# Layer 1 of a two-layer graph kernel: an adjacency row sent as one packet instead of two

## The chip, the cores and the metric

One core of one Trainium2 chip runs the whole program. The metric is device time in microseconds (us) of that core, the median of the runs. A profiled execution of the same program gives the trace from which the rows below are read.

## The reference, cut to what matters

There are 5000 nodes with 128 features. A layer takes `h = max(layernorm(x), 0)` and adds the layer's output to `x`. Only layer 1 is touched by the change:

```python
h = jnp.maximum(_layernorm(x, axis=-1), 0.0)
adj = A * (y @ y.T)                  # A: 5000 x 5000 of 0 and 1, float32; y: one-hot, 16 classes
row_l1 = jnp.maximum(jnp.sum(jnp.abs(adj), axis=1, keepdims=True), 1e-12)
x = x + 0.9 * ((adj / row_l1) @ h) + 0.1 * h0
```

Layer 2 is an attention over the same adjacency `A` (a softmax over the neighbours of each node); it reads the adjacency from a mask that layer 1 leaves behind.

## The kernel before, in words

The adjacency has 5000 rows. Layer 1 works on 40 units of 125 rows each, and four units make a group. A unit's rows lie on 125 partitions of `abuf`, one of five slots, as 5000 elements of 8-bit floats; three further partitions hold a code of the classes. The load turns float32 into the 8-bit type on the way, so a row is 20000 bytes where it is read and 5000 where it is written. GpSimd issues it (L354).

For each unit there are five octets. In an octet TensorE does a fill (L451: eight small products of 128 columns of `abuf` each, into two PSUM banks), ScalarE turns the result into the mask (L634), VectorE makes 0 and 1 of it (L941), and three octets later TensorE adds the products with `h` (L467). The order is written out in `SEQ`: for the first two units the octets alternate, from unit 2 on the five octets of a unit follow each other. A fill takes the columns from left to right: octets 0 and 1 need columns 0 to 2003 (`CUT` is 2004), octets 2 to 4 the others.

Before, `load(u, piece)` sends a unit in two pieces, the columns up to `CUT` and the rest, and each piece in two transfers, rows 0 to 111 and rows 112 to 124 (`WIDE` is 112). So a unit is four transfers. Each slot has two semaphores, and TensorE waits for the first piece at octet 0 and for the second at octet 2. A slot is loaded anew when the last fill of the unit that held it is done (`blk_v`), so up to five units are under way.

Other work around it:

- At the start `h` is built in ten parts. VectorE normalises a part (L828), ScalarE makes its high half and its full value (L592, L596), and GpSimd the low half (`low_h`, L368). GpSimd's loads of units 2 to 4 stand between calls of `low_h`, that of unit 5 behind the last.
- SP has a queue of its own on the same DMA engines. For each group it loads a part of `h0` (L266, 256 KB), once VectorE has added the part before it; for each of the first five groups it also sends the group's mask out to DRAM (L289, the spill, 2500 KB). VectorE waits for `h0` in the middle of its work on the next group (`add_h0`).
- GpSimd adds the two halves of a group's sums (L361) between loads.

Of the kernel before, what the change touches and what calls it, by code (L numbers as in the profile page):

```python
# [42 lines left out]
N = 5000  # L43
# [9 lines left out]
HALF = GROUPS // 2  # L53
UNITS = GROUPS * T
SLOTS = 5
PITCH = N + 8
CUT = 2 * 2 * GR + 4
KS = 8
# [55 lines left out]
def graph_layers(nc, x, adj, h0, y, w, a1, a2, out, spill, f1_dram):  # L114
    with ExitStack() as ctx:
# [3 lines left out]
        def sem(name):  # L119
            return ctx.enter_context(nc.semaphore(name))  # L120
# [17 lines left out]
        def at(lo, n, dt=F32):  # L138
            v = arena[:, lo:lo + n]
            return v if dt == F32 else v.bitcast(dt)  # L140
# [7 lines left out]

        abuf = at(10360, SLOTS * PITCH // 4, F8).rearrange("p (s c) -> p s c", s=SLOTS)
        beyond = at(10360, SLOTS * PITCH // 4).rearrange("p (s c) -> p s c", s=SLOTS)[:, :, N // 4:PITCH // 4]  # L150
        gbuf = at(16620, 1024, F8).rearrange("p (s k c) -> p s k c", s=4, k=KS)
# [54 lines left out]
        stats_set, var_set, std_set = sem("stats_set"), sem("var_set"), sem("std_set")  # L206
        za_set, za_split, h_set = sem("za_set"), sem("za_split"), sem("h_set")
        h0_in, h0_added = sem("h0_in"), sem("h0_added")
        adj_in = [[sem(f"adj_in{i}_{j}") for j in range(2)] for i in range(SLOTS)]
        x_pad, ones_set, pads_set = sem("x_pad"), sem("ones_set"), sem("pads_set")  # L210
        code8_set, none_left, diag_set = sem("code8_set"), sem("none_left"), sem("diag_set")
        blk_v = sem("blk_v")
# [114 lines left out]
        @block.gpsimd  # L327
        def _(pool):
            nc.gpsimd.memset(ident[:], 0.0).then_inc(pool_step, 1)
            nc.gpsimd.memset(diag, 0.0).then_inc(pool_step, 1)  # L330
            nc.gpsimd.memset(beyond, 0.0).then_inc(pads_set, 1)
            nc.gpsimd.memset(const[:, 0:1], EPS).then_inc(const_set, 1)
            nc.gpsimd.memset(const[:, 3:4], 1.0).then_inc(const_set, 1)
            bits = ctab.rearrange("p m (d c b a) -> p m d c b a", d=2, c=2, b=2)
            for i, sign in enumerate((1.0, -1.0)):
                nc.gpsimd.memset(bits[:, 0, :, :, :, i].rearrange("p d c b -> p (d c b)"), 2.0 * sign
                                 ).then_inc(ctab_set, 1)
                for d in range(2):
                    nc.gpsimd.memset(bits[:, 1, d, :, i, :], (2.0 - d) * sign).then_inc(ctab_set, 1)
                    nc.gpsimd.memset(bits[:, 2, d, i, :, :].rearrange("p b a -> p (b a)"),  # L340
                                     (1.0 + d) * sign).then_inc(ctab_set, 1)
            pool.wait_ge(pool_step, 2)
            nc.gpsimd.affine_select(out=ident[:], in_=ident[:], compare_op=ALU.not_equal, fill=1.0,
                                    base=0, pattern=[[-1, P]], channel_multiplier=1).then_inc(ident_set, 1)
            nc.gpsimd.affine_select(out=diag, in_=diag, compare_op=ALU.not_equal, fill=EDGE,
                                    base=0, pattern=[[-1, RB]], channel_multiplier=1).then_inc(diag_set, 1)

            def load(u, piece):

                if u >= SLOTS and piece == 0:  # L350
                    pool.wait_ge(blk_v, LAST[u - SLOTS] + 1)
                c0, c1 = ((0, CUT), (CUT, N))[piece]
                for lo, hi in ((0, WIDE), (WIDE, RB)):
                    pool.dma_start(abuf[lo:hi, u % SLOTS, c0:c1], adj[u * RB + lo:u * RB + hi, c0:c1]  # L354
                                   ).then_inc(adj_in[u % SLOTS][piece], 16)

            def add_parts(p):

                pool.wait_ge(staged, (p + 1) * T)
                v = sums[p % 2]  # L360
                nc.gpsimd.tensor_tensor(v[:, :, 0:F], v[:, :, 0:F], v[:, :, F1:F + F1], ALU.add  # L361
                                        ).then_inc(summed_a, 1)

            def low_h(c):

                pool.wait_ge(za_split, 2 * c + 2)
                hg = hm[:, c * T:(c + 1) * T]
                nc.gpsimd.tensor_tensor(hg[:, :, F1:F + F1], za[:, c % 2], hg[:, :, 0:F], ALU.subtract  # L368
                                        ).then_inc(h_set, 1)

            pool.wait_ge(x_in[GROUPS - 2], 16)
            for piece in range(2):
                for u in range(2):
                    load(u, piece)
            low_h(0)
            low_h(1)
            for u in range(2, SLOTS):
                load(u, 0)
                load(u, 1)
                low_h(2 * u - 2)  # L380
                low_h(2 * u - 1)
            low_h(8)
            low_h(9)
            for u in range(SLOTS, UNITS):
                load(u, 0)
                load(u, 1)
                if u % T == 0 and u // T >= 2:
                    add_parts(u // T - 2)
            add_parts(GROUPS - 2)
            add_parts(GROUPS - 1)  # L390

            for i in range(2):
                pool.wait_ge(pm_set, i + 1)
                nc.gpsimd.partition_all_reduce(gm[:, i:i + 1], pm[:, i:i + 1], P, RMAX).then_inc(gm_set, 1)

            pool.wait_ge(bw_set, 1)
            for c in range(GROUPS):
                if c:
                    pool.wait_ge(xm_set, c)
                nc.gpsimd.tensor_tensor(  # L400
                    zs[:, :, 1, :], wh[:, c * T:(c + 1) * T, 0:F1],
                    dwc[:, c * T:(c + 1) * T].unsqueeze(2).to_broadcast([P, T, F1]), ALU.mult
                    ).then_inc(zx_set, 1)

        @block.tensor
        def _(pe):
# [8 lines left out]
            def set_free(what):  # L415

                i = TURN_OF[what] - SETS
                if i < 0:
                    return
                kind, n = TURNS[i]  # L420
                if kind == "octet":
                    pe.wait_ge(mask_set, n + 1)
                elif kind == "rows":
                    pe.wait_ge(ht_set, n + 1)
                else:
                    pe.wait_ge(wh_out, n + 1)

            def banks_of(what):
                i = TURN_OF[what] % SETS
                return ps[:, 2 * i:2 * i + 2, :]  # L430

            def fill(s):

                u, o = SEQ[s]
                g, t = u // T, u % T
                if s == 0:
                    pe.wait_ge(codes_in, 16)
                    pe.wait_ge(pads_set, 1)
                    pe.wait_ge(pick_set, 1)
                if o == 0:  # L440
                    pe.wait_ge(adj_in[u % SLOTS][0], 32 * (u // SLOTS + 1))
                    if t == 0:
                        pe.wait_ge(pick_in[g % 2], 16 * (g // 2 + 1))
                if o == 2:
                    pe.wait_ge(adj_in[u % SLOTS][1], 32 * (u // SLOTS + 1))
                set_free(("octet", s))
                banks = banks_of(("octet", s))
                for i in range(KS):
                    k = o * KS + i
                    c = k // T * GR + k % T * RB  # L450
                    last = nc.tensor.matmul(banks[:, i // 4, i % 4 * RB:(i % 4 + 1) * RB],  # L451
                                            abuf[:, u % SLOTS, c:c + P], pick[:, g % 2, t * RB:(t + 1) * RB],
                                            start=True, stop=True)
                last.then_inc(blk_v, 1)
# [32 lines left out]
            for s in range(LEAD):  # L487
                fill(s)
            for s in range(STEPS):
                if s + LEAD < STEPS:  # L490
                    fill(s + LEAD)
                for what in extras(s):
                    set_free(what)
                    (transpose_h if what[0] == "rows" else project)(what[1], banks_of(what))
                add(s)
# [685 lines left out]
```

## Time and profile before

| | us |
|---|---|
| median of 3 runs | 749.6 |
| lowest, highest | 747.73, 750.24 |
| profiled execution | 746.52 |
| its span in the trace | 744.6 |
| TensorE (products) busy | 652.7 (88%) |
| VectorE busy | 611.5 (82%) |
| ScalarE busy | 569.5 (76%) |
| GpSimd busy | 149.2 (20%) |

The span is the time from the first to the last recorded instruction. TensorE's busy time counts pipelined products, so it is not its peak. Layer 1 ends at about 325 us of the span. All times in the rows are counted from the start of the span.

### The profile page before, as it was taken

To read this page: it belongs to the slowest core of one execution; us is meant where nothing else is said; L and a number is where in the kernel's file an instruction comes from. 1 tells how busy PE (TensorE), PEld (TensorE's weight loads), DVE (VectorE), ACT (ScalarE), POOL (GpSimd) and SP (SyncE) were. 2 spreads that over 40 slices of the span, in tenths; PEclk is the share of its full clock that TensorE was granted. 3 is DMA by queue.
4 is the path that set the end of the run, shared out by engine and by line. 5 is a ranking of instruction groups with operands and counts; after the bars stand their busy time and mean duration, and the time that the engine had idled before them with its cause. 6 is when DMAs were issued, how large, how long until landed. Compare 5 with 4: busy or idle time off the path is not lost.

```text
span 744.6 us, 17227 instructions
## 1 busy us (share of the span) xinstructions
PE 652.7 (88%) x6527; PEld 574.0 (77%) x6527; DVE 611.5 (82%) x1317; ACT 569.5 (76%) x772; POOL 149.2 (20%) x213
## 2 busy tenths in 40 slices
PE   0559999979999999952778999999999999999994
PEld 0449998869899999951556888888888888888883
DVE  7786676655766776765999999999999999999993
ACT  3477877757778778743887989797979797979794
POOL 3566445234352552001220000000000000000000
PEclk9999999999999999995999999999999999999998
DMA  8969999999999999401004040404060000000000
GB/s 178 104 75 177 142 215 212 119 212 114 216 109 112 109 107 111 55 27 43 1 1 153 2 152 0 152 0 152 0 207 0 14 0 14 0 14 0 14 7 21
DMA packets 36552, 62.19 MB, mean 84 GB/s; under 512 B 9676, under 2 KB 30078, under 8 KB 35218
## 3 DMA queue, kind: packets, MB, share of 16 engines
q0 software_dynamic: 12800, 25.01, 33.8%
q1 hardware_dynamic: 22678, 36.00, 14.0%
q8 instruction: 32, 0.52, 0.3%
q10 hardware_dynamic: 1020, 0.48, 0.3%
q14 instruction: 22, 0.18, 0.1%
HBM read 121.08 MB, written 15.40 MB: 183 GB/s over the span
## 4 chain that ended last, share of the span: by engine, by line
PE 70%; DMA 11%; DVE 10%; issue 4%; ACT 2%; POOL 1%; ACTq 0%; DVEq 0%
PE ps L529 42%; PE ps L467 17%; DMA arena<-in_adj_dram 9%; PE ps L451 9%; DVE arena L987 4%; DVE arena L828 2%; PE ps L483 1%; DMA arena<-class_code 1%; ACT arena L709 1%; DVE arena L941 1%; PE ps L476 1%; DMA class_code<-mask 1%; DVE arena L1000 1%; POOL arena L354 1%; DVE stage L804 1%
## 5 line engine op out<-in xcount | busy, mean ns | idle before, releaser
L529 PE MATMUL ps<-arena 128*128 128x258 f16 x3200 | 362.0, 273 | 27.0 <-DVE arena L1000 11.2
L529 PEld LDWEIGHTS ps<-arena 128*128 128x128 bf16 x3200 | 310.8, 98 | 78.2 <-issue 14.5
L987 DVE SCALAR_TENSOR_TENSOR arena<-arena,mask 128x500 bf16<-128x500 f32 x400 | 282.1, 746 | 0.1
L634 ACT ACTIVATE mask<-ps 128x1000 fp8e5<-128x1000 f32 x200 | 199.5, 1008 | 56.3 <-PE ps L451 54.7
L699 ACT ACTIVATE arena<-arena 128x1000 bf16<-128x1000 bf16 x200 | 198.6, 1037 | 35.2 <-PE ps L529 18.2
L467 PE MATMUL ps<-arena 128*128 128x257 f16 x1600 | 211.8, 275 | 12.2 <-POOL arena L368 7.7
L941 DVE TENSOR_SCALAR arena<-mask 128x1000 fp8e5<-128x1000 uint8 x200 | 138.0, 690 | 89.5 <-ACT mask L634 86.2
L467 PEld LDWEIGHTS ps<-arena 128*128 128x128 fp8e5 x1600 | 148.6, 98 | 31.0 <-POOL arena L368 10.9
L451 PE MATMUL ps<-arena 128*128 128x125 fp8e5 x1600 | 123.8, 222 | 13.5 <-DMA arena<-in_adj_dram 7.4
L354 POOL DMA_DIRECT2D arena<-in_adj_dram x160 | 110.2, 696 | 118.8 <-PE ps L451 100.8
L451 PEld LDWEIGHTS ps<-arena 128*128 128x128 fp8e5 x1600 | 107.4, 100 | 20.5 <-DMA arena<-in_adj_dram 8.8
L1000 DVE TENSOR_SCALAR arena<-arena 128x1000 bf16<-128x1000 bf16 x173 | 70.8, 410 | 9.7 <-PE ps L529 8.3
L692 ACT ACTIVATE arena<-arena 128x1000 bf16<-128x1000 bf16 x27 | 28.0, 1037 | 6.6 <-PE ps L529 5.9
L709 ACT ACTIVATE stage<-ps,arena 128x258 f32<-128x258 f32 x40 | 19.6, 489 | 15.6 <-PE ps L529 15.6
L695 ACT ACTIVATE arena<-arena,const 128x1000 bf16<-128x1000 bf16 x27 | 30.5, 1128 | 0.9
L828 DVE TENSOR_SCALAR arena<-xs,mv,inv 128x128 f32<-128x128 f32 x80 | 27.5, 397 | 0.1
L400 POOL TENSOR_TENSOR stage<-arena 128x516 f32<-128x516 f32 x10 | 12.1, 1211 | 39.5 <-DVE arena L1056 32.5
L709 ACT ACTIVATE arena<-ps,arena 128x258 f32<-128x258 f32 x40 | 19.7, 493 | 0.0
L1056 DVE TENSOR_TENSOR arena<-stage,arena 128x1032 f16<-128x1032 f32 x10 | 12.2, 1222 | 6.4 <-ACT arena L681 6.4
L609 ACT ACTIVATE inv<-mv,const 128x4 f32<-128x4 f32 x10 | 3.0, 298 | 16.2 <-DVE mv L888 16.2
L681 ACT CAST arena<-stage 128x1032 f16<-128x1032 f32 x10 | 10.6, 1064 | 6.1 <-POOL stage L400 5.9
L368 POOL TENSOR_TENSOR arena<-arena 128x512 f16<-128x512 f32 x10 | 11.8, 1181 | 16.2 <-ACT arena L596 16.1
(123 smaller groups left out, 268.4 us busy)
## 6 DMA issues: line engine op xcount, KB each, us to landing
arena<-in_adj_dram POOLq DMA_DIRECT2D x40, 327.7 KB, 22.2
mask_spill<-mask SPq DMA_DIRECT2D x5, 2500.0 KB, 13.5
mask<-mask_spill SPq DMA_DIRECT2D x5, 2500.0 KB, 9.6
arena<-in_adj_dram POOLq DMA_DIRECT2D x40, 219.2 KB, 20.0
arena<-f_row SPq DMA_DIRECT2D x10, 250.0 KB, 6.4
xs<-in_x_dram SPq DMA_DIRECT2D x9, 256.0 KB, 5.8
arena<-in_L_gnn_h_dram SPq DMA_DIRECT2D x9, 256.0 KB
out_dram<-xs SPq DMA_DIRECT2D x10, 224.0 KB
```

The lines of the kernel that those rows point to most:

```text
L354: pool.dma_start(abuf[lo:hi, u % SLOTS, c0:c1], adj[u * RB + lo:u * RB + hi, c0:c1]).then_inc(adj_in[u % SLOTS][piece], 16)
L451: last = nc.tensor.matmul(banks[:, i // 4, i % 4 * RB:(i % 4 + 1) * RB], abuf[:, u % SLOTS, c:c + P], pick[:, g % 2, t * RB:(t + 1) * RB], ...
L467: last = nc.tensor.matmul(acc_a[u % 2], gbuf[:, s % 4, i, :], hm[:, k, 0:F + F1], start=(k == 0), stop=(k == NT - 1))
L529: last = nc.tensor.matmul(acc_b[:, t, m, :], src[:, p % 4, j * GW + t * RB:j * GW + t * RB + P], xm[:, k, m].rearrange("p h c -> p (h c)") ...
L634: nc.scalar.activation(mask[:, g % HALF, o * KS:(o + 1) * KS, t * RB:(t + 1) * RB].rearrange("p (b k) c -> p b k c", b=2), banks_of(("octe ...
L695: nc.scalar.activation(mneg[:, p % 4, 0:2 * GW], mneg[:, p % 4, 0:2 * GW], ACT.Relu, bias=const[:, 3:4], scale=-1.0).then_inc(neg_step, 1)
L699: nc.scalar.activation(mpos[:, p % 4, 0:2 * GW], vbuf[:, p % 4, 0:2 * GW], ACT.Relu).then_inc(mp_set, 1)
L709: last = nc.scalar.activation(raw[m][:, t].rearrange("p h c -> p (h c)"), acc_b[:, t, m, :], ACT.Copy, scale=factor[:, dsn(g4 + t, 1)])
L828: last = nc.vector.tensor_scalar(dst[:, t, :], one(xs, k), mv[:, dsn(k, 1), 0], inv[:, dsn(k, 1)], ALU.subtract, ALU.mult)
L941: nc.vector.tensor_scalar(gbuf[:, s % 4, :, 0:RB], mask[:, g % HALF, o * KS:(o + 1) * KS, t * RB:(t + 1) * RB].bitcast(U8), 0.0, None, ALU ...
L987: last = nc.vector.scalar_tensor_tensor(vbuf[:, p % 4, j * GW:(j + 1) * GW], f1b[:, dsn(q % HALF * GW, GW)], nf2[:, k:k + 1], m, ALU.is_gt ...
L1000: nc.vector.tensor_scalar(mneg[:, p % 4, 0:2 * GW], vbuf[:, p % 4, 0:2 * GW], 12582912.0, 12582912.0, ALU.add, ALU.is_equal).then_inc(mn_s ...
```

## The change

From unit 2 on, `load` sends all 5000 columns of a row together: two transfers for each unit (rows 0 to 111, rows 112 to 124) instead of four. One semaphore for each slot is left, and TensorE waits for it at octet 0. Units 0 and 1 (`SPLIT` is 2) are still sent in two pieces; the second piece has a semaphore of its own, for which octet 2 of these units waits.

```diff
-        adj_in = [[sem(f"adj_in{i}_{j}") for j in range(2)] for i in range(SLOTS)]
+        adj_in = [sem(f"adj_in{i}") for i in range(SLOTS)]
+        adj_rest = [sem(f"adj_rest{u}") for u in range(SPLIT)]
...
-            def load(u, piece):
-
-                if u >= SLOTS and piece == 0:
+            def load(u, c0=0, c1=N, rest=None):
+
+                if u >= SLOTS:
                     pool.wait_ge(blk_v, LAST[u - SLOTS] + 1)
-                c0, c1 = ((0, CUT), (CUT, N))[piece]
                 for lo, hi in ((0, WIDE), (WIDE, RB)):
                     pool.dma_start(abuf[lo:hi, u % SLOTS, c0:c1], adj[u * RB + lo:u * RB + hi, c0:c1]
-                                   ).then_inc(adj_in[u % SLOTS][piece], 16)
+                                   ).then_inc(adj_in[u % SLOTS] if rest is None else rest, 16)
...
-            for piece in range(2):
-                for u in range(2):
-                    load(u, piece)
+            for u in range(SPLIT):
+                load(u, 0, CUT)
+            for u in range(SPLIT):
+                load(u, CUT, N, adj_rest[u])
             low_h(0)
             low_h(1)
-            for u in range(2, SLOTS):
-                load(u, 0)
-                load(u, 1)
+            for u in range(SPLIT, SLOTS):
+                load(u)
                 low_h(2 * u - 2)
                 low_h(2 * u - 1)
             low_h(8)
             low_h(9)
             for u in range(SLOTS, UNITS):
-                load(u, 0)
-                load(u, 1)
+                load(u)
                 if u % T == 0 and u // T >= 2:
                     add_parts(u // T - 2)
...
                 if o == 0:
-                    pe.wait_ge(adj_in[u % SLOTS][0], 32 * (u // SLOTS + 1))
+                    pe.wait_ge(adj_in[u % SLOTS], 32 * (u // SLOTS + 1))
                     if t == 0:
                         pe.wait_ge(pick_in[g % 2], 16 * (g // 2 + 1))
-                if o == 2:
-                    pe.wait_ge(adj_in[u % SLOTS][1], 32 * (u // SLOTS + 1))
+                if o == 2 and u < SPLIT:
+                    pe.wait_ge(adj_rest[u], 32)
```

## Rows read from the trace of the kernel before

**Rows 1.** The page: slices, queues (packets, MB, share), costliest groups, transfers (us to landing).

```profile
DMA  8969999999999999401004040404060000000000
...
q0 software_dynamic: 12800, 25.01, 33.8%
...
L354 POOL DMA_DIRECT2D arena<-in_adj_dram x160 | 110.2, 696 | 118.8 <-PE ps L451 100.8
...
mask_spill<-mask SPq DMA_DIRECT2D x5, 2500.0 KB, 13.5
```

**Rows 2.** Waits, all engines: us in total, times, longest.

```profile
POOL arena L354 <- PE ps L451: 100.8, 31, 9.4
...
PE ps L451 <- DMA arena<-in_adj_dram: 7.4, 3, 3.9
```

**Rows 3.** TensorE in order of time, 196 to 214 us: start, us, work, idle before.

```profile
201.19 0.61 PE L451 MATMUL ps<-arena 128*128 128x125 fp8e5 x8 [1.01 <-DMA arena<-in_adj_dram]
...
205.16 0.61 PE L451 MATMUL ps<-arena 128*128 128x125 fp8e5 x8
...
207.86 0.62 PE L451 MATMUL ps<-arena 128*128 128x125 fp8e5 x8
```

**Rows 4.** Line 354 from 175.3 to 178.3 us, the load of unit 23.

```profile
L354 POOL DMA_DIRECT2D arena<-in_adj_dram x4: 539/641/1092, 175.4 to 177.6; - x4
...
DMA to landing us min/median/max: 26.7/28.3/30.2
```

**Rows 5.** Transfer queues from 146 to 152 us: packets, MB, share of 16 engines.

```profile
q0 software_dynamic: 324, 0.64, 105.0%
```

**Rows 6.** Transfer queues from 136 to 142 us, h0 under way.

```profile
q0 software_dynamic: 303, 0.58, 94.1%
q1 hardware_dynamic: 302, 0.15, 11.6%
```

**Rows 7.** Transfer queues from 155 to 161 us, a spill under way.

```profile
q1 hardware_dynamic: 88, 1.74, 68.6%
q0 software_dynamic: 89, 0.21, 33.6%
q8 instruction: 1, 0.02, 1.0%
```

**Rows 8.** SP's issues in order of time, 50 to 260 us (L289 spill, L266 h0).

```profile
64.36 0.35 SPq L289 DMA_DIRECT2D mask_spill<-mask  x1
...
75.01 0.38 SPq L266 DMA_DIRECT2D arena<-in_L_gnn_h_dram  x1
...
130.73 0.38 SPq L266 DMA_DIRECT2D arena<-in_L_gnn_h_dram  x1
...
161.28 0.38 SPq L266 DMA_DIRECT2D arena<-in_L_gnn_h_dram  x1
...
194.83 0.38 SPq L266 DMA_DIRECT2D arena<-in_L_gnn_h_dram  x1
...
224.24 0.38 SPq L266 DMA_DIRECT2D arena<-in_L_gnn_h_dram  x1
252.10 0.38 SPq L266 DMA_DIRECT2D arena<-in_L_gnn_h_dram  x1
```

**Rows 9.** All engines in order of time, 39 to 48 us.

```profile
39.50 2.03 DVE L828 TENSOR_SCALAR arena<-xs,mv,inv 128x128 f32<-128x128 f32 x4
...
40.26 1.19 POOL L368 TENSOR_TENSOR arena<-arena 128x512 f16<-128x512 f32 x1 [3.24 <-ACT arena L596]
41.39 2.39 POOL L354 DMA_DIRECT2D arena<-in_adj_dram  x4
...
42.04 2.99 DVE L828 TENSOR_SCALAR arena<-xs,mv,inv 128x128 f32<-128x128 f32 x4
42.10 0.61 ACT L596 ACTIVATE arena<-arena 128x512 f32<-128x512 f32 x1
...
43.80 1.14 POOL L368 TENSOR_TENSOR arena<-arena 128x512 f16<-128x512 f32 x1
```

**Rows 10.** Chain that ended last, 30 to 56 us: start, us, what.

```profile
42.12 2.90 DVE arena L828 x4
```

More of the change, by code:

```diff
@@ L55 @@
 SLOTS = 5
+SPLIT = 2
 PITCH = N + 8
```

## The prediction

> **What bounds the kernel now.** I read the page first, then the waits, TensorE's order of time, the landings, and last the order in which the transfer queues share the engines. In the slices of the page the DMA row is full through the first two fifths of the span and falls when layer 1 ends [rows 1]. TensorE is nearly full there too, so two limits lie close together. The waits tell them apart: TensorE stands 7.4 us for the adjacency in three places, while GpSimd, which issues the adjacency, idles 100.8 us until a slot is free [rows 2]. From 146 to 152 us the adjacency queue alone fills the DMA engines, 105.0% by their recorded times [rows 5]: inside layer 1 it is the transfer engines, not the issue, that make TensorE late.
>
> The last place is the one that counts. The load of unit 23 issues its last transfer at 177.6 us and that lands 30.2 us later, at 207.8 [rows 4]. TensorE begins the first octet of unit 23 at 205.16 and the third at 207.86, right on that landing, since the first two octets need only columns 0 to 2003 [rows 3]. After it TensorE never waits for an adjacency row again (three waits in all, the last at 201.19 [rows 2, 3]). So the end of layer 1, and all that follows on TensorE, hangs on the landing of unit 23.
>
> What the waits cost together is seen in SP's issues of h0, one for each group of four units: undisturbed they are 27.86 us apart (224.24 to 252.10), but between 130.73 and 224.24 three groups take 93.51 instead of 83.58, so 9.9 us are lost [rows 8].
>
> **The whole-row wait.** The first octet now waits for the whole row, where only the third did. If unit 23 lands when it lands now, its first octet starts at 207.86 instead of 205.16: 2.70 us later, and everything behind it too [rows 3]. This is the cost of the change. Bounds: nothing, if the landing comes 2.7 us earlier; 2.70 at most, since two octets are all that is now done ahead.
>
> **The row as one packet.** A unit is now 320 packets of the software queue (12800 over 40 units [rows 1]): 250 pieces of rows and 70 short ones that tell of completion. With the queue full and no other traffic 324 of them go in 6 us, so a unit takes 6.00 x 320 / 324 = 5.93 us, which is 759 ns an engine for a row (x 16 / 125) [rows 5]. A packet of the changed kernel reads 20000 bytes, and the trace has packets of that size, the spills: 68.6% of 16 engines over 6 us for 88 packets, 748 ns each [rows 7]. The difference, 11 ns a row or 0.09 us a unit, I take as the gain. The units whose transfers run without a pause before unit 23 lands are 5 to 23, nineteen of them: 1.7 us. Bounds: nothing, if a row costs as before. At most 5.1: in the spill's stretch the recorded times add up to 103.2% of the engines, so a 20000-byte packet may hold an engine for 748 / 1.032 = 725 ns only, which is 5.66 us a unit and 0.27 less than now. I stay near the lower end, since 1.7 compares the two rows without a correction.
>
> The Trainium skill ("DMA: Bandwidth & Descriptors", Why small descriptors are slow) puts a fixed overhead of about 3 cycles on each packet inside the engine. At its 850 MHz and ten packets fewer an engine and unit, that is an estimate of 0.035 us a unit, 0.7 us over nineteen, and the sum below would be 1.0 us higher; no run here shows that overhead by itself.
>
> **The other queue.** SP's queue and the adjacency queue take turns packet by packet: 302 against 303 while h0 is under way [rows 6], 88 against 89 during a spill [rows 7], the short packets counted. After the change a unit is 160 packets, 125 rows and 35 short ones, so each turn of the adjacency is twice as long, and what SP moves slows down. h0 is 512 packets of 512 bytes: now 512 / 302 x 6 = 10.2 us; afterwards 512 adjacency turns, 3.2 units of 5.84 us, plus 1.2 us of its own (36.9 ns a packet [rows 6]) = 19.9. A spill is 128 packets: now 8.7 us, afterwards 0.8 unit (4.7) + 6.0 of its own = 10.7. A group needs both, 30.6 us, and they lie in one queue in order. Followed through: the first spill is issued at 64.36 and starts about 4.8 us later (13.5 to landing [rows 1] less 8.7), ends at 79.9; the h0 issued at 75.01 lies behind it. Adding 19.9 and 10.7 in turn, the h0 used last before 130.73 lands at 130.4, the next three at 161.0, 191.6 and 222.2, against their uses before 161.28, 194.83 and 224.24 [rows 8]. They come just in time; VectorE, which waits for h0 in order with its octets, should not stand. That is cover with a margin of some tenths, and the first rival is its end.
>
> The same delay helps the adjacency. Work is only moved between two queues of the same engines, and what SP's queue has not done when unit 23 lands is time that the adjacency had. Today the h0 issued at 194.83 is 80% done at 207.8 (from 199.6 on, 10.2 us), 1.0 us of engine time; afterwards the last spill is done at 202.3 and that h0 has had about a sixth of its time, 0.2 us. So unit 23 lands 0.8 us earlier. Bounds: nothing, and 2.0, if the last spill drags past that point by a third.
>
> **GpSimd.** Of 160 transfers 84 stay; the 76 removed are 53 us at the 696 ns of the page's row [rows 1]. Nearly all is hidden in the 100.8 us in which GpSimd waits for a free slot [rows 2], and an earlier issue behind a landing time of some 30 us brings nothing; without that cover a unit would cost 1.4 us. One place is not hidden. At the start h is built by a chain of VectorE, ScalarE and GpSimd. ScalarE is done at 42.71, but GpSimd issues four transfers from 41.39 to 43.78 and only then does its part of h, at 43.80. VectorE's normalising, which ends with GpSimd's operation each time, takes 2.99 us there and 2.03 the time before [rows 9]; it is on the chain of waits with all of its 2.90 us [rows 10]. Two transfers take half, to 42.6; GpSimd then starts on ScalarE's end, at 42.75, so 1.05 us is gained. The load of unit 5 stands behind this chain, so TensorE's start and the transfers both move by it, and so do the h0 times above. Bounds: nothing, if another engine holds the chain; 1.2, the two transfers.
>
> Removed waits of TensorE at octets 2, the new semaphores and the loads of units 0 and 1, which stay split, I cost at nothing: those two keep their pieces, and units 2 to 4 land long before TensorE has finished the slow start.
>
> **Sum.** +2.70 - 1.7 - 0.8 - 1.05 = -0.85 us. The profiled execution, 746.5 us (span 744.6), would become 745.7; it stands 3.1 under the median of the runs, 749.6, which becomes 748.8. What a measurement of this kernel can tell is about 0.3%, 2.2 us, so the forecast is no change.
>
> **Rivals.**
> - h0 comes late (slower). If the 4.8 us from issue to first packet are not hidden behind the spill but once fall between two transfers of SP, the h0 after it lands 4.8 us later; with the 1.05 from the start and the margins above VectorE is late, and TensorE's adds behind it, by about 4 us: 753.6. For it: margins of tenths, and one queue in order. Against: each h0 is issued some 10 us before the spill ahead of it ends. It decides once an h0 lands more than 3 us later than worked out.
> - A row costs what it did, and the queues stay as they are: +2.70 - 1.05 = +1.65, 751.3; without the gain at the start 752.3. The same comes out if a row of 5000 elements is still cut in two packets, so that the change does not do what it says.
> - A row costs 725 ns: 2.70 - 5.1 - 0.8 - 1.05 = -4.25, 745.3. For it: engines that overlap packets; against: the uncorrected rows.
> - All waiting goes: if every transfer held the engines for a fixed time besides its bytes, two fewer in a unit would free more than is missing. The most to gain is the 9.9 us lost and the 1.05: 738.7. [...] Against it: q0 alone fills 105.0% of the engines [rows 5], so nothing stands between transfers that are queued; the trace speaks against it, and it is left 4 in 100.
>
> **Chances.** The sum as worked out, 0.42; a row no cheaper, 0.18, of which a third ends beyond +0.3%; h0 late 0.18; a row of 725 ns 0.18; all waiting gone 0.04. Faster by over 0.3%: 0.18 + 0.04 = 0.22. Slower: 0.18 + 0.06 = 0.24. Within: 0.54. The range reaches from 745.3 to 753.6; the forecast's own is 747 to 751.
>
> **What would show it.** The software queue with about 6700 packets; a pure adjacency stretch at 5.84 us a unit; h0 under way for some 20 us; GpSimd's operation at 42.75; TensorE's waits moved from third octets to first ones, about as long together. Wrong would be: VectorE waiting for h0, a unit still at 5.93 or down to 5.66, or a last wait well before or behind unit 23.

## The result and the profile after

The changed kernel takes 758.0 us (median of 4 runs, 756.4 to 760.3) against 748.7 before (the median of four runs now): a ratio of 1.0139, 95% interval 1.0116 to 1.0161. It is slower by 9 to 10 us, where no change was forecast and the range ended at 753.6. The profiled execution took 756.7 us with a span of 754.7, 10.1 more than before.

The page of the changed kernel, with the lines that answer to [rows 1]: the DMA row of the slices, the queues (packets, MB, share of 16 engines), the chain that ended last by line, the costliest groups (busy, mean ns | idle before, releaser) and the transfers:

```profile
DMA  8979999999999999202002130404050000000000
...
q0 software_dynamic: 6720, 25.01, 32.6%
...
PE ps L529 42%; DMA arena<-in_L_gnn_h_dram 21%; PE ps L467 10%; PE ps L451 5%; DVE arena L987 4%; DVE arena L828 2%; DMA arena<-class_code 1%; ACT arena L709 1%; DVE arena L941 1%; PE ps L483 1%; DMA class_code<-mask 1%; DVE arena L1000 1%; DVE stage L804 1%; DVE xs L857 0%; ACT mask L634 0%
...
L355 POOL DMA_DIRECT2D arena<-in_adj_dram x84 | 61.9, 741 | 160.1 <-PE ps L451 149.0
...
L857 DVE SCALAR_TENSOR_TENSOR xs<-arena,xs 128x256 f32<-128x256 f32 x20 | 7.6, 421 | 23.5 <-DMA arena<-in_L_gnn_h_dram 23.4
...
mask_spill<-mask SPq DMA_DIRECT2D x5, 2500.0 KB, 27.9
```

The packets came out as worked out, 6720, and GpSimd's transfers too, 84. New is that the loading of h0 holds 21% of the chain that ended last. VectorE's addition of h0 (L857) waits 23.4 us for it, and a spill lands 27.9 us after its issue, where 13.5 were enough [rows 1].

The chain of the changed kernel from 70 to 240 us (start, us, what) is hardly anything but h0:

```profile
74.23 27.92 DMA arena<-in_L_gnn_h_dram
...
102.97 32.14 DMA arena<-in_L_gnn_h_dram
...
135.92 32.22 DMA arena<-in_L_gnn_h_dram
...
168.95 33.07 DMA arena<-in_L_gnn_h_dram
...
202.83 31.46 DMA arena<-in_L_gnn_h_dram
```

Each part is asked for as soon as the part before it is added, and takes 28 to 33 us to land, while a group of four units wants one each 27.86 us. A loop of issue, landing and addition has taken over the pace. VectorE in order of time, 130 to 140 us, and TensorE in order of time, 133 to 145 us (start, us, work, idle before):

```profile
135.13 0.76 DVE L857 SCALAR_TENSOR_TENSOR xs<-arena,xs 128x256 f32<-128x256 f32 x2 [5.77 <-DMA arena<-in_L_gnn_h_dram]
135.81 0.68 DVE L941 TENSOR_SCALAR arena<-mask 128x1000 fp8e5<-128x1000 uint8 x1
```

```profile
136.54 1.90 PE L467 MATMUL ps<-arena 128*128 128x257 f16 x8 [3.65 <-DVE arena L941]
```

VectorE stands 5.77 us for h0; the octet behind it on VectorE is late, and TensorE, which adds that octet, stands 3.65 us. SP's issues of the changed kernel, 70 to 300 us (L268 is h0, L291 the spill), answer to [rows 8]:

```profile
102.97 0.38 SPq L268 DMA_DIRECT2D arena<-in_L_gnn_h_dram  x1
118.46 0.33 SPq L291 DMA_DIRECT2D mask_spill<-mask  x1
135.92 0.38 SPq L268 DMA_DIRECT2D arena<-in_L_gnn_h_dram  x1
...
168.95 0.38 SPq L268 DMA_DIRECT2D arena<-in_L_gnn_h_dram  x1
...
202.83 0.38 SPq L268 DMA_DIRECT2D arena<-in_L_gnn_h_dram  x1
235.10 0.38 SPq L268 DMA_DIRECT2D arena<-in_L_gnn_h_dram  x1
261.42 0.38 SPq L268 DMA_DIRECT2D arena<-in_L_gnn_h_dram  x1
289.29 0.38 SPq L268 DMA_DIRECT2D arena<-in_L_gnn_h_dram  x1
```

From 102.97 to 235.10 four groups take 132.1 us, 33.0 each. The issue that stood at 224.24 before stands at 235.10, 10.9 later: the whole loss lies there. Behind the last spill the groups come back to 26.3 and 27.87, and the issue of 252.10 stands at 261.42, 9.3 later.

### The profile page after: what moved, and what is told of

It is laid out like the page before. It is cut to its first block, busy times and chain, and to the rows that moved or that the text cites. A ratio compares the mean times of both kernels' runs of the same rounds, so it can differ in the third digit from the quotient of the medians.

```text
span 754.7 us, 17113 instructions
## 1 busy us (share of the span) xinstructions
PE 658.0 (87%) x6527; PEld 577.3 (76%) x6527; DVE 609.6 (81%) x1317; ACT 569.5 (75%) x772; POOL 100.8 (13%) x137
## 3 DMA queue, kind: packets, MB, share of 16 engines
q0 software_dynamic: 6720, 25.01, 32.6%
## 4 chain that ended last, share of the span: by engine, by line
PE 58%; DMA 23%; DVE 11%; issue 5%; ACT 2%; POOL 1%; ACTq 0%; DVEq 0%
PE ps L529 42%; DMA arena<-in_L_gnn_h_dram 21%; PE ps L467 10%; PE ps L451 5%; DVE arena L987 4%; DVE arena L828 2%; DMA arena<-class_code 1%; ACT arena L709 1%; DVE arena L941 1%; PE ps L483 1%; DMA class_code<-mask 1%; DVE arena L1000 1%; DVE stage L804 1%; DVE xs L857 0%; ACT mask L634 0%
## 5 line engine op out<-in xcount | busy, mean ns | idle before, releaser
L467 PE MATMUL ps<-arena 128*128 128x257 f16 x1600 | 215.4, 278 | 24.4 <-DVE arena L941 18.7
L467 PEld LDWEIGHTS ps<-arena 128*128 128x128 fp8e5 x1600 | 150.0, 99 | 45.2 <-DVE arena L941 17.0
L451 PEld LDWEIGHTS ps<-arena 128*128 128x128 fp8e5 x1600 | 108.6, 100 | 12.5 <-DMA arena<-class_code 6.0
L355 POOL DMA_DIRECT2D arena<-in_adj_dram x84 | 61.9, 741 | 160.1 <-PE ps L451 149.0
L857 DVE SCALAR_TENSOR_TENSOR xs<-arena,xs 128x256 f32<-128x256 f32 x20 | 7.6, 421 | 23.5 <-DMA arena<-in_L_gnn_h_dram 23.4
## 6 DMA issues: line engine op xcount, KB each, us to landing
mask_spill<-mask SPq DMA_DIRECT2D x5, 2500.0 KB, 27.9
```

The costliest lines, as they stand in the source:

```text
L467: last = nc.tensor.matmul(acc_a[u % 2], gbuf[:, s % 4, i, :], hm[:, k, 0:F + F1], start=(k == 0), stop=(k == NT - 1))
```

## The experiments

Three theories were put against each other. Q: the long packets make SP's queue late, and h0 with it. W: the wait for whole rows stops TensorE. R: rows in long packets land later by themselves. Each ratio is to the kernel before, run beside it on the same chip; that one's medians were 746.8 to 747.2 us there.

**The whole-row wait alone.** The kernel before, with one more wait:

```diff
                 if o == 0:
                     pe.wait_ge(adj_in[u % SLOTS][0], 32 * (u // SLOTS + 1))
+                    if u >= 2:
+                        pe.wait_ge(adj_in[u % SLOTS][1], 32 * (u // SLOTS + 1))
```

> The kernel before (two pieces of a row, four transfers a unit), but TensorE waits at octet 0 of units 2 to 39 for both pieces: the whole-row wait alone. Theory Q (the queue): the loss of 9.3 us comes from SP's queue, whose h0 lands later than VectorE needs it because each turn of the adjacency is twice as long; here the packets are short, h0 stays under way for about 11 us, VectorE does not wait for it, and only the two octets show: 749 to 752 us against 748.7. Theory W (the wait): the loss is TensorE standing at octet 0 for whole rows; then this kernel is as slow as the changed one, 756 to 760.

Measured: 749.7 us against 747.1, ratio 1.0023 (1.0004 to 1.0042). The wait is worth 1.7 us (0.3 to 3.1), and W falls as the cause of the loss.

**Two buffers for h0.** The changed kernel; a part of h0 is asked for one group earlier:

```diff
-        h0buf = za[:, 1]
+        h0bufs = [za[:, 1], sb("h0b", [P, T, F])[:, :, :]]
...
-                load_tiles(h0buf, h0, g, h0_in)
+                for n in ((0, 1) if g == 0 else (g + 1,)):
+                    if n < GROUPS:
+                        load_tiles(h0bufs[n % 2], h0, n, h0_in[n % 2])
```

> The changed kernel with two buffers for h0 instead of one: each part of h0 is asked for one group earlier, so it may take 50 us instead of 28. Packets, transfers and TensorE's waits are those of the changed kernel. Theory Q: VectorE waits for h0 no more and the 9.3 us go; what is left is the forecast's own sum, 746 to 751 us. Theory W: 756 to 760, as now. A third theory R (the long packets make the adjacency itself land later): also 756 to 760, with TensorE waiting for the adjacency.

Measured: 755.4 us, ratio 1.0104 (1.0071 to 1.0137). VectorE no longer waits for h0, yet three quarters of the loss stay. TensorE in order of time, 119 to 200 us of this kernel, shows where:

```profile
123.67 1.00 PE L453 MATMUL ps<-arena 128*128 128x125 fp8e5 x8 [4.45 <-issue]
...
157.23 1.00 PE L453 MATMUL ps<-arena 128*128 128x125 fp8e5 x8 [2.68 <-issue]
...
190.43 0.60 PE L453 MATMUL ps<-arena 128*128 128x125 fp8e5 x8 [3.70 <-issue]
```

These are the first octets of units 12, 16 and 20, each the first of a group, and the profile names no releaser. What only such an octet waits for is `pick`, the class codes of the group: three packets that SP issues behind the spill. The stall went from one user of SP's queue to the next. The waits of this kind are five, 13.2 us together. That pick is what was waited for was still an inference here; a run further down takes it out of the queue.

**Half of h0.** The changed kernel; for groups 1 to 6 two of the four tiles of h0 are left out:

```diff
-                load_tiles(h0buf, h0, g, h0_in)
+                if 1 <= g <= 6:
+                    sp.dma_start(h0buf[:, 0:2], tiles(h0, g, 2)).then_inc(h0_in, 16)
+                else:
+                    load_tiles(h0buf, h0, g, h0_in)
```

> The changed kernel with only the first two of four tiles of h0 loaded for groups 1 to 6 (the other half of h0 is left out there): 256 packets instead of 512 in SP's queue for each. Theory Q: h0 is under way for 11 to 15 us instead of 22 to 28, VectorE does not wait for it, 746 to 751 us. Theories W and R: 755 to 760, since the adjacency and TensorE's waits stay.

Measured: 744.6 us, ratio 0.9961 (0.9943 to 0.9979). With half of h0's packets in SP's queue the loss is gone, though the adjacency's packets and the semaphores that TensorE waits for are those of the changed kernel. Less is moved here, so the same cut was made in the kernel before:

> A control for the run with half of h0: the kernel before with the same half of h0 left out for groups 1 to 6. Theory Q (SP's queue comes late behind long packets): with so little in SP's queue it is late in neither kernel, so long and short packets give about the same time, 743 to 747 us here against 744.6 there. Theory W (the wait for whole rows) or R (long packets land later): this kernel stays ahead of that run by the 9 us of the change, 735 to 738 us.

Measured: 744.4 us, ratio 0.9953 (0.9934 to 0.9971). With little in SP's queue, long and short packets take the same time. R and W would have set these two 9 us apart.

**A row in two packets, two transfers.** The first attempt gave the row as two halves that lie side by side.

> The changed kernel with each row given to the transfer as two halves of 2500 elements: still two transfers a unit and still one wait for the whole row, only the packet is half as long. Theory Q: turns as before, h0 under way for about 12 us, no wait of VectorE for h0, 748 to 752 us (the whole-row wait of 2.7 less the 1.05 of the start). Theory W: 756 to 760. If the two halves are put together again to one packet, the queue shows some 6700 packets and the run tells nothing.

Measured: 758.4 us, ratio 1.0141, and 6720 packets: the halves went as one packet, so it only repeats the changed kernel. A gap of four bytes in the middle of each slot keeps them apart:

```diff
+                        dst = abuf[lo:hi, u % SLOTS, 0:N + 8].rearrange("p (h c) -> p h c", h=2)[:, :, 0:N // 2]
+                        src = src.rearrange("p (h c) -> p h c", h=2)
...
-                    c = k // T * GR + k % T * RB
+                    c = k // T * GR + k % T * RB + (4 if k >= NT // 2 else 0)
```

> The changed kernel with a gap of four bytes in the middle of each slot, so that the two halves of a row cannot be put together: two packets of 2500 elements a row, but still two transfers a unit and one wait for the whole row. One buffer for h0, picks in SP's queue, as in the changed kernel. Theory Q says that the length of the packet is the cause: some 12000 packets, h0 under way for 11 to 13 us, no wait of VectorE for h0, 748 to 752 us. If the number of transfers or the whole-row wait is the cause: 755 to 760.

Measured: 746.7 us, ratio 0.9991 (0.9978 to 1.0003), with no wait for h0. The page shows that the rows stayed cut:

```profile
q0 software_dynamic: 11904, 25.01, 33.4%
```

Two transfers a unit and the wait for the whole row are in this kernel, and it is as fast as before. Of the parts of the change only the length of the packet is left to make the loss.

**Picks out of SP's queue as well.** The changed kernel with two h0 buffers, the picks issued by ScalarE:

```diff
-                    sp.dma_start(pick[RB:P, (g + 1) % 2].bitcast(U8),
+                    act.dma_start(pick[RB:P, (g + 1) % 2].bitcast(U8),
```

> The changed kernel with two buffers for h0, and the small loads of the class codes (pick, 3 packets for each group) issued by ScalarE into its own queue instead of SP's. With two h0 buffers alone VectorE waited no more, but TensorE stood at the first octet of units 12, 16, 20 and 24, where it waits for the pick of a new group, which lies in SP's queue behind h0 and the spill. Theory Q: nothing that is needed soon is left in SP's queue, the loss goes, 745 to 750 us. Theories W and R: 754 to 758.

Measured: 743.1 us, ratio 0.9938 (0.9914 to 0.9962). The standing at the first octets of groups is gone, so it was the pick. The loss is gone too, and the kernel is 4 us faster than before, 2 us below the lowest that Q allowed. Two controls ask where these come from: the same two edits on the kernel before, and on the kernel with the gap.

> A control: the kernel before, with short packets, with the two h0 buffers and the picks in ScalarE's queue. The changed kernel with these two edits took 743.05 us against 747.24 of before. If they only take SP's lateness away, which the kernel before does not have, this run is like before, 746 to 748 us, and the rest of the change (long packets, two transfers) is worth some 4 us once SP's queue is not needed in time. If the edits help short packets as much, 742 to 744, and the long packets are worth nothing.

> Two transfers a unit and the wait for the whole row, but two packets of 2500 elements a row (the gap in the slot), with two h0 buffers and picks in ScalarE's queue: the 743.05 us run (0.9938 of before) with short packets. The same edits on the kernel before, four transfers and short packets, took 748.94 (1.0024). If the long packet itself is worth the 4 to 6 us between those two, by taking half of the turns from SP's queue instead of a third while rows are short of time: 746 to 749 us here. If having two transfers instead of four is: 742 to 744.

Measured: 748.9 us, ratio 1.0024 (1.0007 to 1.0041), and 746.5 us, ratio 0.9994 (0.9985 to 1.0004). With short packets the edits bring nothing, with four transfers or with two. So the long packet is worth 0.6% (0.9938 against 0.9994, some 4 us) once nothing that is needed soon lies in SP's queue. In the profiled executions the gain comes in the stretch with the spills: the first octet of unit 12 begins at 119.45 us with short packets and at 119.53 with long ones, that of unit 24 at 211.75 and at 208.08.

**Spreading the spills.** In the kernel before, groups with a spill are short of transfer time. Their spills were sent later:

```diff
+SPILL_AT = (0, 2, 4, 5, 7)
...
-                if g < HALF:
+                if g in SPILL_AT:
+                    n = SPILL_AT.index(g)
                     sp.wait_ge(mask_set, (g + 1) * PER)
```

> The kernel before with the five spills spread out: sent at the end of groups 0, 2, 4, 5 and 7 instead of 0 to 4, each still a group ahead of its need. The waits for the adjacency cost 9.9 us in the kernel before because a group with a spill needs 4 x 5.93 + 7.2 = 30.9 us of the transfer engines and a period is 27.86; a group without one needs 24.9. Spread out, the lead that the slots give is used up only in part: 5 x 3.0 less 4 x 2.9 leaves some us of lead over, so most of the 9.9 us go: 738 to 744 us. If the waits have another cause than the spills' crowding, 746 to 749.

Measured: 739.4 us, ratio 0.9898 (0.9873 to 0.9924). TensorE's waits for the adjacency, 7.4 us before [rows 2], are nearly gone, so they were the spills' crowding:

```profile
PE ps L453 <- DMA arena<-in_adj_dram: 1.4, 3, 0.8
```

> The changed kernel with the spills sent at the end of groups 0, 2, 4, 5 and 7, one h0 buffer, picks in SP's queue. Theory Q: in a group without a spill h0 and the pick have SP's queue for themselves, h0 lands 23 to 26 us after its issue, inside the period of 27.86; VectorE waits for h0 only where a spill lies ahead of it, and less than 6 us each time. Between 738 and 746 us, above the 739.4 of before with spread spills if some wait is left. Theory W or R: 748 to 752, the 9 us of the change on top of 739.4.

Measured for the same edit on the changed kernel: 747.0 us, ratio 0.9989 (0.9975 to 1.0003), a little above the expected 738 to 746. VectorE's waits for h0 shrink but stay, as the waits of this kernel show (us in total, times, longest):

```profile
DVE xs L859 <- DMA arena<-in_L_gnn_h_dram: 14.1, 4, 5.4
```

> All together: the changed kernel with two h0 buffers, picks in ScalarE's queue and spread spills. Nothing waits for SP's queue and the transfers have no crowded stretch. If long packets are worth the 1.05 us at the start and some tenths of a microsecond a unit, and the wait for whole rows costs nothing once rows land early: 736 to 739 us, at or below the 739.4 of before with spread spills. If the whole-row wait still costs two octets: 740 to 742.

Measured for all together: 737.1 us, ratio 0.9862 (0.9841 to 0.9883). This beats both kernels; the adjacency is waited for here for 1.0 us in all. Beside the spread kernel before (0.9898) the intervals meet, so of these two it can only be said that it is not slower.

## Why the prediction was wrong

**The step that failed** is "The other queue", and in it the size of one term: h0 and a spill in SP's queue, 30.6 us for a group, which was said to come "just in time". It measured 33.0. The mechanism was right in kind. The turns are still one to one, which doubles what a turn costs; the transfer queues of the changed kernel from 121 to 127 us, h0 under way, answer to [rows 6] (packets, MB, share):

```profile
q0 software_dynamic: 160, 0.62, 98.0%
q1 hardware_dynamic: 160, 0.10, 7.0%
```

At 160 turns in 6 us, 512 packets of h0 are 19.2 us, and 19.9 was worked out: a turn cost what was forecast. What was wrong is the number of turns. The forecast gave a group 640 of them, 512 for h0 and 128 for the spill. It counted the adjacency's short packets but left out those of SP's own queue, and the pick. The transfer queues of the changed kernel from one landing of h0 to the next, 135.11 to 168.14 us:

```profile
q0 software_dynamic: 709, 2.73, 78.4%
q1 hardware_dynamic: 691, 3.06, 23.7%
```

That is 691 turns in 33.03 us, 47.8 ns each; 30.6 us for 640 turns is 47.8 as well. By their sizes the 691 are 512 rows of h0, 140 rows of spills, 36 short packets of 4 bytes and 3 of pick. The 39 short ones are worth 1.9 us. The other 0.6 us are 12 more rows of spills than the 128 of one, likely from engines that run ahead of the others and were already on the next spill.

From landing to landing (102.97 + 32.14 = 135.11, then 168.14, 202.02, 234.29) a group took 33.0 us instead of 30.6, and the first of them came 3.4 us later than followed through (102.15 against 98.75, which is 99.8 less 1.05). Four times 2.4 and 3.4 make 13: the last landing, 234.29, is 13.1 later than the 221.15 of the forecast (222.2 less 1.05). The forecast's margin takes 2.3 of it, with the 0.81 from a landing to the next issue, and 10.9 are left, by which the issue that stood at 224.24 is late.

The engines do drift apart. A transfer's completion comes from each of the 16 engines, and in the changed kernel's trace those of the five spills lie within 2.0, 5.3, 9.2, 13.5 and 13.2 us; before it was 1.3 to 2.1. Of the h0 issued at 102.97 three completions come by 127.8 and thirteen from 131.1 to 135.1. A unit's second transfer has thirteen rows, so thirteen engines may have a row more to move in each unit than the other three; no run tried it, nor what the drift costs.

**The rival had the wait, not its cause or price.** "h0 comes late" was given 0.18 and 753.6: one lateness of 4.8 us, once, from a gap between two transfers. There was no gap: SP's queue took its 691 turns against 709. The lateness was in the count of turns, and it comes back in each group: five waits of VectorE, 23.4 us, came of it. Its bound, an h0 more than 3 us late, was passed at the first one. The packet turns behind it agree with the Trainium skill ("DMA: Bandwidth & Descriptors", Queues, rings and completion order), by which an engine changes between queues at the end of a packet; the page has a packet hold some 9 to 17 descriptors, while here the queues change after each row, 160 to 160.

**The pick was left out.** The prediction followed h0 and the spills through SP's queue, and not the three packets of pick between them. With two h0 buffers it alone held most of the loss.

**The hinge moved.** The sum hung on the landing of unit 23. Line 355 of the changed kernel from 176.9 to 178.6 us, the load of unit 23, and TensorE in order of time, 196 to 214 us:

```profile
L355 POOL DMA_DIRECT2D arena<-in_adj_dram x2: 542/787/1032, 177.0 to 177.5; - x2
...
DMA to landing us min/median/max: 19.3/21.0/22.7
```

```profile
203.45 1.37 PE L467 MATMUL ps<-arena 128*128 128x257 f16 x8 [4.20 <-DVE arena L941]
...
211.29 0.60 PE L451 MATMUL ps<-arena 128*128 128x125 fp8e5 x8
```

The row lands at 200.2 and is used at 211.29: TensorE is late by VectorE, and the +2.70 of the whole-row wait never came up. Alone it measured 1.7 us, in the bounds given.

**The start was right.** All engines of the changed kernel in order of time, 39 to 48 us, answering to [rows 9]:

```profile
40.44 1.19 POOL L369 TENSOR_TENSOR arena<-arena 128x512 f16<-128x512 f32 x1 [3.25 <-ACT arena L596]
41.57 1.36 POOL L355 DMA_DIRECT2D arena<-in_adj_dram  x2
...
42.22 2.02 DVE L828 TENSOR_SCALAR arena<-xs,mv,inv 128x128 f32<-128x128 f32 x4
...
42.97 1.19 POOL L369 TENSOR_TENSOR arena<-arena 128x512 f16<-128x512 f32 x1
```

GpSimd's parts of h follow each other in 2.53 us instead of 3.54, and VectorE's normalising is back at 2.02: 1.0 us, as the 1.05 foretold. The first spill is issued at 63.59 instead of 64.36 [rows 8], so 0.8 of it reached the rest.

**The row as one packet** was to be 0.09 us a unit cheaper. While h0 is under way, the engines' time less h0's share is 6.00 - 0.42 = 5.58 us for 160 packets, one unit; before it was (6.00 - 0.70) x 320 / 303 = 5.60 [rows 6]. That is no gain worth the name, and too rough to exclude 0.09. The 11 ns a row behind the 0.09 were in part a misreading: one of the 88 packets in [rows 7] is a short one, and the 87 rows alone are recorded with 756.5 ns each, 2.5 less than 759.

**Work moved between the queues** was given 0.8 us. (By the forecast's own times h0 would have had over a quarter of its 19.9 us at 207.8, not a sixth, which makes it 0.7.) With SP's queue out of the way the long packet is worth some 4 us, where this term and the cheaper row together were given 2.5. As the row is hardly cheaper, most of it falls to this term. Its likely reason is the one given, the adjacency's larger share beside SP's transfers: from 101 to 107 us, a spill under way, the changed kernel's queues show 75 packets against 74 and 45.1% of the engines for the adjacency, where it had 33.6% [rows 7].

```profile
q1 hardware_dynamic: 74, 1.42, 55.8%
q0 software_dynamic: 75, 0.29, 45.1%
```

The controls show that the packet's length makes the 4 us; that it does so by this share is argued.

**The fixed price of a transfer**, held against the forecast with 0.04, did not come: it had 11 us to gain, and two transfers instead of four, with short packets, left the kernel as it was (0.9991). Against the run with the whole-row wait alone (1.0023) that is 0.3%, 2.4 us, of which the start can be 0.8; the two runs also differ in where a row is cut.

## What to carry to other kernels

Where two queues take turns packet by packet, the length of one queue's packets sets the speed of the other: before lengthening packets, go through everything in the other queue that somebody waits for, the smallest loads too, and compare issue to landing with the period in which it is needed. Count every packet of that queue, the short ones too, since each took a turn here, and price a lateness in a loop once for each time round the loop. Long packets paid here only when what is needed soon was asked for earlier or moved to another queue, and moving bulk traffic out of the crowded stretch paid more than the packets did.

## What the runs showed of the hardware

Two halves of a row that lie side by side at both ends go as one packet, even when the access names them as two (6720 packets); a gap of four bytes at the destination keeps them two (11904). The turns between a queue with 20000-byte reads and one with 512-byte reads stayed one to one, 160 to 160 in 6 us, and the short packets of SP's queue took turns too: 39 of the 691 of a group. VectorE's normalising, 1.11 us for four tiles without company (at 25.44 us in the changed kernel), ends with GpSimd's operation when both run, and a GpSimd operation that is held up by transfers holds it too (2.99 us before, 2.02 after).
